# A gated cross-attention and soft-MoE kernel: opening and first turn in another order

### Which function is being tuned?

```python
# layer 1: x1 = x + tanh(g0) * (rmsnorm(layernorm(x)) @ W + b + depool(context)[token])
h = rmsnorm(layernorm(x), g_res) @ W_in + b_in
h_patch = rmsnorm(ctx, g_init)[..., :128]
s = decayed_scan(h_patch)                    # over the 77 patches
mask = zeros(4, 512).at[cumsum(lens) - 1].set(1)
x1 = x + tanh(g_xattn) * (s[clip(cumsum(mask) - 1, 0, 76)] + h)

# layer 2: soft mixture of experts
xn, sn = rmsnorm(layernorm(x1)), rmsnorm(slot_embeds)
logits = einsum('bnd,esd->bnes', xn, sn)
dispatch = softmax(logits, over tokens)      # D
combine = softmax(logits, over all slots)    # C
slots = einsum('bnd,bnes->besd', xn, dispatch)
eo = gelu(slots @ w1 + b1) @ w2 + b2
out = x1 + tanh(g_ffn) * einsum('bmd,bnm->bnd', eo, combine)
```

### What does the change do?

On the sync queue W is loaded ahead of the slot embeddings. The sums of squares of the slots come from bn_stats on VectorE (mean and variance, then three small operations) and no longer from a ScalarE square and a VectorE reduction. ScalarE squares the first context after copying x0's transpose and taking the tanh; GpSimd takes the root for x ahead of the one for the first context. ScalarE rounds the slot matrix (sn_hi) ahead of the patches of batches 1 to 3. On VectorE the marks of batches 1 and 2 and the statistics of batch 2 come later, the one-hot of batches 1 and 2 comes between the first two scaled logits of a turn. On TensorE product_W(1) and the logits (0,0) and (0,1) stand ahead of count(1) and the second decay product, and the logits (1,0) and (1,1) and count(2) stand between the transposes of C of batch 0. The number of keep_warm matmuls there falls from two to one, and two of the four products of x0's transpose with the identity go ahead of product_W(0).

```diff
--- before.py
+++ after.py
...
@@ -306,8 +309,8 @@
         @block.sync
         def _(sp):
             sp.dma_start(x_sb[:, 0, :], x[0].rearrange("(p t) d -> p (t d)", t=NT)).then_inc(ld_x[0], 16)
+            sp.dma_start(W_sb[:], WT_in).then_inc(ld["W"], 16)
             sp.dma_start(slot_raw[:], slot_embeds.rearrange("e s d -> (e s) d").rearrange("(j p) d -> p j d", p=P)).then_inc(ld["slots"], 16)
-            sp.dma_start(W_sb[:], WT_in).then_inc(ld["W"], 16)
             sp.dma_start(cst[:, C_FIRST:], small[:, C_FIRST:]).then_inc(ld["rest"], 16)
             sp.dma_start(ctx_sb[:, 1:, :], ctx_in[1:B].rearrange("b p d -> p b d")).then_inc(ld["ctx"], 16)
             for b in range(1, B):
@@ -390,7 +393,10 @@
                                         ALU.subtract).then_inc(w_lo_ready, 1)
 
             def ctx_scale(b0, b1_):
-                pool.wait_ge(s_ctxss, b1_)
+                if b0:
+                    pool.wait_ge(s_ctxss, b1_ - b0)
+                else:
+                    pool.wait_ge(s_ctxss0, 1)
                 nc.gpsimd.tensor_scalar(ctx_ms[:, b0:b1_], ctx_ss[:, b0:b1_], 1.0 / DG, RMS_EPS, ALU.mult, ALU.add).then_inc(s_ctxms, 1)
                 pool.wait_ge(s_ctxms, 1 if b1_ == 1 else 2)
                 pool.wait_ge(s_ctxone, 1)
@@ -405,9 +411,9 @@
 
             pool.wait_ge(ld["small"], 16)
             nc.gpsimd.tensor_tensor(gg_col[:], cols[:, V_NG:V_NG + 1], cols[:, V_SG:V_SG + 1], ALU.mult).then_inc(s_ggcol, 1)
+            scale1(0, 1)
             ctx_scale(0, 1)
             gains(0, 1)
-            scale1(0, 1)
             pool.wait_ge(s_slotms, 1)
             pow_half(slot_r[:], slot_ms[:], P, ET).then_inc(s_slotr, 1)
             pool.wait_ge(ld["slots"], 16)
@@ -423,10 +429,12 @@
             for b in range(B):
                 if b + 1 < B:
                     scale2(b + 1)
-                if b + 2 < B:
-                    scale1(b + 2, b + 3)
+                if b == 1:
+                    scale1(3, 4)
                 if b + 1 < B:
                     normalised(b + 1)
+                if b == 0:
+                    scale1(2, 3)
                 if b < B - 1:
                     shift(b, 0 if b < B - 2 else HALF)
                     if b + 2 < B:
@@ -447,7 +455,7 @@
 
             def square_ctx(b):
                 act.wait_ge(ld["ctx0"], 16)
-                nc.scalar.activation(ctx_sq[:, b, :], ctx_sb[0:PL, b, :], ACT.Square, accum_out=ctx_ss[:, b:b + 1]).then_inc(s_ctxss, 1)
+                nc.scalar.activation(ctx_sq[:, b, :], ctx_sb[0:PL, b, :], ACT.Square, accum_out=ctx_ss[:, b:b + 1]).then_inc(s_ctxss0, 1)
 
             def scaled_product(b):
 
@@ -509,13 +517,11 @@
 
             act.wait_ge(s_half, 1)
             nc.scalar.activation(gelu_try[:], half_neg[:, 0:1], ACT.Square).then_inc(s_table, 1)
-            square_ctx(0)
-            act.wait_ge(ld["slots"], 16)
-            nc.scalar.activation(s_sq, slot_raw[:].rearrange("p j d -> p (j d)"), ACT.Square).then_inc(s_ssq, 1)
             act.wait_ge(s_x0T, 1)
             nc.scalar.activation(xT[:, 0, :, :], pT[0][:].rearrange("p (t q) -> p t q", q=P), ACT.Copy).then_inc(s_xT0, 1)
             act.wait_ge(ld["small"], 16)
             nc.scalar.activation(tanh_g[:], cst[:, C_GATES:C_GATES + 2], ACT.Tanh).then_inc(s_tanh, 1)
+            square_ctx(0)
             act.wait_ge(s_Wcp, 1)
             act.wait_ge(s_tanh, 1)
             nc.scalar.activation(Wc[:], pL[0][:, 0:D], ACT.Copy, scale=tanh_g[:, 0:1]).then_inc(s_Wc, 1)
@@ -528,10 +534,10 @@
             act.wait_ge(s_ggcol, 1)
             nc.scalar.activation(slotT[:], pT[1][:], ACT.Copy, scale=gg_col[:, 0:1]).then_inc(s_slotTs, 1)
             round_x1T(0)
+            act.wait_ge(s_sn, 1)
+            nc.scalar.activation(sn_hi[:], pT[1][:], ACT.Copy, scale=-ROOT_D).then_inc(s_snhi, 1)
             for b in range(1, B):
                 patches(b)
-            act.wait_ge(s_sn, 1)
-            nc.scalar.activation(sn_hi[:], pT[1][:], ACT.Copy, scale=-ROOT_D).then_inc(s_snhi, 1)
             scaled_product(1)
             act.wait_ge(s_depp, 2)
             nc.scalar.activation(depool[:, 1:, :], pM[0:PL + 1, 0:(B - 1) * D].rearrange("p (b d) -> p b d", d=D), ACT.Copy,
@@ -719,9 +725,6 @@
             dve.wait_ge(s_bound, 1)
             nc.vector.tensor_scalar(inside[:], bound[:], 0.0, None, ALU.is_ge).then_inc(s_inside, 1)
             token_stats1(0)
-            dve.wait_ge(ld["W"], 16)
-            dve.wait_ge(ld["small"], 16)
-            nc.vector.tensor_scalar(Wg[:], W_sb[:], cols[:, V_GRES:V_GRES + 1], GAIN1, ALU.mult, ALU.mult).then_inc(s_Wg, 1)
             def repeated(b0, b1_):
 
                 dve.wait_ge(s_rows, 1)
@@ -736,34 +739,51 @@
                 dve.wait_ge(s_counts, 2 if b0 else 1)
 
             repeated(0, 1)
+            dve.wait_ge(ld["W"], 16)
+            dve.wait_ge(ld["small"], 16)
+            nc.vector.tensor_scalar(Wg[:], W_sb[:], cols[:, V_GRES:V_GRES + 1], GAIN1, ALU.mult, ALU.mult).then_inc(s_Wg, 1)
             dve.wait_ge(s_iota, 1)
             mark_begun(0)
-            dve.wait_ge(s_ssq, 1)
-            nc.vector.tensor_reduce(slot_ss[:], s_sq.rearrange("p (j d) -> p j d", j=ET), AX.X, ALU.add).then_inc(s_slotss, 1)
+
+            dve.wait_ge(ld["slots"], 16)
+            for k in range(ET // 2):
+                last = nc.vector.bn_stats(slot_stats[:, k, :], slot_raw[:, 2 * k:2 * k + 2, :].rearrange("p i d -> p d i"))
+            last.then_inc(s_slotst, 1)
+            dve.wait_ge(s_slotst, 1)
+            slot_mean = slot_stats[:].rearrange("p k (i s) -> p (k i) s", i=2)[:, :, 1]
+            slot_var = slot_stats[:].rearrange("p k (i s) -> p (k i) s", i=2)[:, :, 2]
+            nc.vector.tensor_tensor(slot_sq[:], slot_mean, slot_mean, ALU.mult).then_inc(s_slotsq, 1)
+            dve.wait_ge(s_slotsq, 1)
+            nc.vector.scalar_tensor_tensor(slot_ss[:], slot_var, 1.0 / D, slot_sq[:], ALU.mult, ALU.add).then_inc(s_slotss, 1)
             dve.wait_ge(s_slotss, 1)
-            nc.vector.tensor_scalar(slot_ms[:], slot_ss[:], NORM_FLOOR ** 2, 1.0 / D, ALU.max, ALU.mult).then_inc(s_slotms, 1)
+            nc.vector.tensor_scalar(slot_ms[:], slot_ss[:], NORM_FLOOR ** 2 / D, None, ALU.max).then_inc(s_slotms, 1)
             make_onehot(0)
             repeated(1, B)
             dve.wait_ge(ld["ctx"], 16)
-            for b in range(1, B):
+
+            def square_ctx(b):
                 nc.vector.scalar_tensor_tensor(ctx_sq[:, b, :], ctx_sb[0:PL, b, :], 1.0, ctx_sb[0:PL, b, :], ALU.mult, ALU.mult,
                                                accum_out=ctx_ss[:, b:b + 1]).then_inc(s_ctxss, 1)
+
+            square_ctx(1)
+            square_ctx(2)
             residual1(0)
             token_stats2(0)
-            mark_begun(1)
+            square_ctx(3)
             rest_x1T(0)
             token_stats1(1)
             dve.wait_ge(s_snhi, 1)
             nc.vector.scalar_tensor_tensor(sn_lo[:], pT[1][:], -ROOT_D, sn_hi[:].bitcast(F32), ALU.mult, ALU.subtract).then_inc(s_snlo, 1)
-            make_onehot(1)
-            mark_begun(2)
+            mark_begun(1)
 
             for b in range(B):
                 scaled_logits(b, 0)
+                if b < 2:
+                    make_onehot(b + 1)
                 scaled_logits(b, 1)
                 least_of_slots(b, 1)
-                if b + 2 < B:
-                    token_stats1(b + 2)
+                if b == 1:
+                    token_stats1(3)
                 if b + 1 < B:
                     residual1(b + 1)
                 scaled_logits(b, 2)
@@ -780,13 +800,19 @@
                     least_over_tokens(b)
                 if b:
                     out_slots(b - 1)
-                if b + 1 < B:
+                if b == 0:
+                    token_stats1(2)
+                    least_over_tokens(0)
+                    rest_x1T(1)
+                elif b + 1 < B:
                     rest_x1T(b + 1)
                     least_over_tokens(b)
+                if b == 0:
+                    mark_begun(2)
                 if 0 < b < B - 1:
                     rest_slotsT(b - 1)
-                if b + 2 < B:
-                    make_onehot(b + 2)
+                if b == 1:
+                    make_onehot(3)
                 if b == B - 2:
                     for t in range(HALF):
                         shift(b, t)
@@ -1006,16 +1032,18 @@
             pe.wait_ge(s_bf, 2)
             count(0)
             pe.wait_ge(s_xT0, 1)
+            for t in range(HALF):
+                mm(pR[:, t * D:(t + 1) * D], xT[:, 0, t, :], ident[:], start=(t == 0), stop=False)
             pe.wait_ge(s_Wc, 1)
             product_W(0)
             pe.wait_ge(ld["rest"], 16)
             pe.wait_ge(s_patch, 1)
             mm(pL[1][0:PL + 1, 0:D], cst[0:PL + 1, C_DEC:C_DEC + PL + 1], patch[:, 0, :], start=True, stop=True).then_inc(s_depp, 1)
-            for t in range(NT):
```

(36 more changed lines are left out.)

### Where does the old version spend its time?

One profiled execution on the slowest core, in us unless ns is written; L12 is line 12 of the kernel. 1 busy time (PEld: TensorE's weight loads), 2 busy tenths in 40 slices (PEclk: granted clock), 3 DMA queues, 4 the chain that ended last, 5 costly groups with the idle time before them and its releaser, 6 DMA issues.

```text
span 109.7 us, 2153 instructions
## 1 busy us (share of the span) xinstructions
PE 100.8 (92%) x766; PEld 89.6 (82%) x766; DVE 70.3 (64%) x182; ACT 59.1 (54%) x141; POOL 54.6 (50%) x71
## 2 busy tenths in 40 slices
PE   5979868958999899988999999999999999999990
PEld 2539446747879799787899899999999999999990
DVE  4597888995899849886897977474432134107251
ACT  1385449376776975968994794954445550000000
POOL 5169984889998949991899800013344000000000
PEclk9999999999999999999999999999999999999999
DMA  1999999980000000000000000000000000000431
GB/s 50 306 338 385 315 346 333 332 261 16 0 3 0 0 9 0 0 0 0 0 6 0 0 0 0 6 0 0 0 0 9 0 0 0 0 6 28 163 131 60
DMA packets 8644, 8.51 MB, mean 78 GB/s; under 512 B 770, under 2 KB 6202, under 8 KB 8634
## 3 DMA queue, kind: packets, MB, share of 16 engines
q1 hardware_dynamic: 8311, 8.28, 23.5%
q10 hardware_dynamic: 323, 0.10, 0.4%
HBM read 7.33 MB, written 1.05 MB: 76 GB/s over the span
## 4 chain that ended last, share of the span: by engine, by line
PE 61%; DVE 14%; POOL 10%; issue 4%; ACT 4%; DMA 3%; ACTq 1%; POOLq 0%
PE pM L1128 7%; PE pL L1150 7%; PE pU L1128 7%; PE pM L950 6%; PE pL L1116 5%; PE pL L903 4%; DVE negL L634 4%; PE pR L1150 3%; DMA cst<-in_small 3%; DVE cmin L645 3%; PE pV L1116 3%; POOL negL L379 2%; PE pR L1116 2%; PE pT L1165 2%; PE pL L964 2%
## 5 line engine op out<-in xcount | busy, mean ns | idle before, releaser
L389 POOL TENSOR_TENSOR w_lo<-w_sb,w_hi 128x512 fp32r<-128x512 f32 x8 | 10.2, 1276 | 16.8 <-DVE w_hi L811 12.8
L379 POOL TENSOR_TENSOR negL<-rows,negL 128x512 f32<-128x512 f32 x10 | 12.6, 1284 | 4.3 <-ACT rows L504 4.3
L634 DVE TENSOR_SCALAR_CACHE_REDUCE negL<-pL,c 128x512 f32<-128x512 f32 x16 | 11.7, 748 | 3.3 <-PE pL L903 3.2
L476 ACT ACTIVATE C<-negL,nmC 128x512 f32<-128x512 f32 x16 | 11.4, 715 | 2.5 <-DVE negL L634 2.5
L950 PEld LDWEIGHTS pM<-zs,negL 128*128 128x128 f32 x72 | 9.3, 191 | 2.1 <-ACT negL L488 1.7
L488 ACT ACTIVATE negL<-negL 128x512 f32<-128x512 f32 x15 | 9.4, 636 | 2.9 <-POOL negL L379 2.7
L950 PE MATMUL pM<-zs,negL 128*128 128x129 f32 x72 | 10.5, 282 | 0.3
L586 ACT ACTIVATE C<-pL,cst 128x256 f32<-128x256 f32 x16 | 6.8, 482 | 4.9 <-PE pL L1116 4.9
L915 PE MATMUL pT<-ident,C 128*128 128x128 f32 x64 | 9.1, 273 | 0.0
L498 ACT ACTIVATE CT<-pT 128x512 f32<-128x512 f32 x14 | 8.0, 605 | 2.0 <-PE pT L915 2.0
L345 POOL TENSOR_TENSOR c<-var,half_neg 128x4 f32<-128x4 f32 x8 | 8.3, 1040 | 0.7
(11 more groups left out here) (211 smaller groups left out, 260.9 us busy)
## 6 DMA issues: line engine op xcount, KB each, us to landing
w_sb<-in_L_ffn_w SPq DMA_DIRECT2D x16, 256.0 KB, 6.1
x_sb<-in_x SPq DMA_DIRECT2D x4, 256.0 KB, 5.6
xT<-in_xT SPq DMA_DIRECT2D x3, 256.0 KB, 6.1
out_y<-x_sb SPq DMA_DIRECT2D x3, 256.0 KB, 2.0
b_sb<-in_L_ffn_b SPq DMA_DIRECT2D x1, 512.0 KB, 7.4
slot_raw<-in_L_ffn_slot_embeds SPq DMA_DIRECT2D x1, 256.0 KB, 3.7
out_y<-x_sb SPq DMA_DIRECT2D x2, 128.0 KB, 1.7
CT<-in_ctx SPq DMA_DIRECT2D x1, 234.0 KB
```

What stands on the lines that cost most here:

```text
L379: nc.gpsimd.tensor_tensor(negL[:, b % 2, t, :], rows[:], negL[:, b % 2, t, :], ALU.subtract).then_inc(shifted, 1)
L389: nc.gpsimd.tensor_tensor(w1_lo[:, e % W_RING, :], w1_sb[:, e, :], w1_hi[:, e % W_RING, :].bitcast(F32), ALU.subtract).then_inc(w_lo_ready, 1)
L476: nc.scalar.activation(C[:, t, :], negL[:, b % 2, t, :], ACT.Exp, bias=nmC[:, b, t:t + 1], scale=-1.0, accum_out=sumC[:, b, t:t + 1]).then ...
L634: nc.vector.tensor_scalar(negL[:, b % 2, t, :], pL[t % 2][:], c2[:, b, t:t + 1], None, ALU.mult, ALU.min, accum_out=nmC[:, b, t:t + 1]).th ...
```

### How fast was the old version?

| | before |
|---|---|
| median of the timed runs | 111.39 us |
| profiled execution | 111.51 us, span 109.7 us |
| PE busy | 100.8 us (92%) |
| DVE busy | 70.3 us (64%) |
| ACT busy | 59.1 us (54%) |
| POOL busy | 54.6 us (50%) |
| granted TensorE clock | 1.00 |
| chain that ended last | PE 61%, DVE 14%, POOL 10%, issue 4%, ACT 4%, DMA 3% |

### What did the forecast say?

One long chain alternating between VectorE and TensorE was taken to set the end. 1.0 us won at the minima less 0.7 lost at the first slots was said to leave 0.3 to 0.5: 111.4 becomes 111.0 us, range 110.2 to 111.8.

### Did it help?

Change in run time: +1.4%.

The changed kernel took 113.17 us in the median (112.41 to 114.08, 11 runs) against 111.49 us for the kernel before (10 runs): ratio 1.0137, 95% interval 1.0100 to 1.0173. The forecast was 111.0 us, in a range of 110.2 to 111.8 us, so the time lies outside the range and on the other side of no change.

A forecast was written before the change was run, and what follows sets the result against it.

The forecast's parts named there:

- The 0.7 us lost in the turn: First turn: logits and count(2) ahead of the last C transposes hold back first exponential and slots, losing 0.7 us.
- The 1.0 us won at the minima: First turn: the transposes of the minima, which began at 24.18 us, should begin about 1.0 us earlier.
- 0.4 us reaching the residual of batch 1: Opening: of the logits' 1.6 us earlier start, about 0.4 us was to reach batch 1's residual.
- the first scaled logits, expected 1.6 us earlier: Opening: slot rounding ahead of patches and logits ahead of count(1) start them near 15.8 us, not 17.41.
- the shifts: GpSimd: the earlier shifts were said not to help, since ScalarE's order holds them.
- The moved statistics: VectorE: the third batch's statistics, 0.76 us, leave its never-idle stretch and run under the transposes of the minima.
- The stated way to a slower end: Late context square delays first patch, depool and residual 0.5 us; late C transposes delay first slots equally: 111.9 us.

The follow-up runs named there:

- the opening's part of the change alone: The kernel before with only the changes to the opening, the first turn wholly as before: 111.98 us, ratio 1.0020.
- the turn's part alone: The kernel before with batch 2's statistics, marks and GpSimd scale later, its one-hot between logits, TensorE's new first-turn order; opening unchanged: 111.66 us, ratio 1.0016.

### Why was the forecast wrong: a loss forecast rightly, and a gain that never came to pay it?

**The main cause.** The new order of the first turn costs 0.82 us between the residual of batch 1 (VectorE's addition that completes x1 of that batch) and the first slots, 0.70 us of it after the transposes of the minima. The gain that was to pay it, an earlier residual of batch 1, did not come, because the new opening delays what that residual waits for: at full clock it starts at 20.34 us, against 20.13 before. In sum that is 1.0 us (with matmuls filling TensorE's idle stretch, which kept its clock at full, the kernel took 112.60 us, ratio 1.0087). The TensorE clock makes the rest (113.17 us, ratio 1.0137): 0.56 us by the ratios.

**The 0.7 us lost in the turn: right.** The forecast held that logits and a count put ahead of the last transposes of C hold the first exponential of D and the first slots back by 0.7 us. From the minima's transposes to the first slots the kernel before takes 5.31 us and the kernel with the opening's part of the change alone 5.30; with the turn's part alone, and with both parts at full clock (idle stretch filled, fourth context square early, all squares early), it is 6.00 or 6.01. The wait is the one forecast: ScalarE's copy of the last transpose waits 0.56 us for TensorE in the changed kernel. From the first slots to the end each of these kernels takes 80.2 us, so what counts is when they start. Two things were left out. The turn's part loses another 0.12 us ahead of the minima's transposes (4.18 or 4.19 us from the residual, against 4.06 before and 4.08 with the opening alone); no run says why. And TensorE's order is not alone in holding the exponential. The diff also puts GpSimd's scale of batch 2 behind the products that normalise batch 1, which the description of the change does not say, and ScalarE has that batch's scaled product ahead of its last copies. With only TensorE's order put back the exponential still came 4.82 us after the minima's transposes, against 4.58 before and 5.33 with the idle stretch filled, and that scaled product waited 0.18 us for GpSimd. The first slots gained nothing there (112.71 us, ratio 1.0114, interval 1.0055 to 1.0174), since the late count held a product ahead of them.

**The 1.0 us won at the minima: wrong, and the step that failed.** The sum had 0.4 us reaching the residual of batch 1 and the rest of the 1.0 us from statistics moved off VectorE. The transposes of the minima came 0.53 us later instead (24.72 against 24.19), 0.34 later at full clock. The forecast took the first scaled logits, expected 1.6 us earlier, as the head of the chain. They did come 1.46 us earlier (15.95 against 17.41 us), but the residual of batch 1 hangs on another branch: squares of the contexts on VectorE, their scales on GpSimd, behind them in GpSimd's list the scale c1 of batch 1, then the scaled product and the depool copy on ScalarE, the depool product on TensorE. With the fourth square moved behind the statistics of x1, GpSimd's context scale started at 13.21 instead of 12.30 us, c1 at 16.19 instead of 15.31, the depool product at 18.93 instead of 18.36. With that one square put back early c1 started at 15.64 us, the depool product at 18.64, and the kernel took 112.01 us, ratio 1.0034 (1.0010 to 1.0057). The forecast had followed VectorE's and TensorE's lists and had taken up GpSimd's only for the shifts and for a late square of the first context. (Its sum, 1.0 won and 0.7 lost, leaves 0.3 us, not the 0.3 to 0.5 it gave.)

**The moved statistics saved nothing here.** Taking the third batch's statistics (0.76 us) off VectorE was counted as a gain. With the old opening it is one: with the turn's part alone the residual of batch 1 starts at 19.44 instead of 20.13 us, and the 0.82 us lost later eat it (ratio 1.0016, 0.9985 to 1.0046). Even where it is won in full, then, the turn's part does not pay for itself. With the new opening the depool product is late and VectorE idles for 1.22 us before that residual, so the 0.76 us mostly lengthen an idle time. With the new opening and the old turn, where the statistics fill that idle time, the wait is 0.24 us, the residual starts at 20.52 us, 0.18 later than with the idle stretch filled, and the kernel took 111.98 us, ratio 1.0020 (0.9981 to 1.0058). So two parts of ratio 1.002 each make 1.0087 at full clock and 1.0137 with its fall: together they claim the same idle time while the turn's loss stays due. By the ratios alone the two parts might add up to the 1.0087. The marks in the traces, one trace each, speak against it: at the residual the turn alone is 0.69 us early and the opening alone 0.39 us late, and both together are not 0.30 us early but 0.21 late. With 0.13 us up to the transposes and 0.70 us in the turn that gives the 1.0 us of span.

**The earlier slot chain brought a collision that was not foreseen.** GpSimd's slot product now starts at 9.0 to 9.7 us, against 10.16 in the kernel before, and runs into VectorE's context squares. With the idle stretch filled two squares lasted 1.2 us instead of 0.42 each, and the residual of batch 0 started at 11.53 us though its depool product, started at 9.57, takes 1.1 us. In the profiled execution of the changed kernel itself one square was caught (1.25 us), and there the residual waited for TensorE, not for the square. With the three squares put ahead, before GpSimd's products, they lasted 0.41 to 0.44 us, the residual of batch 1 started at 19.11 us, 1.02 before its old place, and the kernel took 111.32 us, ratio 0.9951 (0.9925 to 0.9977), that is half a per cent faster than before, with the turn's new order and its loss still in it. The Trainium skill, "SBUF — State Buffer", section "Who interferes with whom", says that VectorE and GpSimd share a pair of ports under an exclusive lock, and that a VectorE operation with both inputs in SBUF contends with GpSimd's reads. The traces agree for the products: the square has two SBUF inputs, and the blocked ones (9.23 to 10.46, 10.39 to 11.59) end only after the GpSimd product beside them (10.18, 11.32). They do not show it for every GpSimd operation: beside its power on 128x4 (9.00 to 10.02 us in the kernel before) the squares kept their 0.42 us.

**The clock was not in the forecast at all.** It was 1.00 in every slice before, and a slower case was priced only by late operations. The late depool copy left TensorE idle for 1.49 us up to 18.93 us, and from about 20.8 to 24.1 us the granted clock was 0.50, the lower of its two levels (1.2 GHz against 2.4). Six matmuls in the idle stretch kept it at full in all six runs. What the fall costs is known only roughly. The ratios say 0.56 us, with intervals that overlap; within the changed kernel the two executions at full clock are 0.8 us below the median of the ten others; and in the trace, from the residual of batch 1 to the first slots, it is 10.55 us with the fall and 10.19 without, 0.36 us. Behind the first slots both take 80.2 us. That trace is of the shortest of the ten, and where the others lost more no trace shows. The Trainium skill, "TensorE: Matmul & The Clock Gate", section "What's actually happening", says that the clock is gated between just these two levels by recent activity; the trace agrees. The fall is not certain, though: with the opening alone the same idle stretch of 1.48 us was there and the clock stayed at full in four of ten executions. Nor is a lower clock new: four of forty executions of the kernel before, run beside the variants, had a mean of 0.97 to 0.983 and took 113.5 to 115.7 us; no trace shows where they fell.

**The stated way to a slower end: half right.** It named the late square of the first context delaying the first patch, and the turn's loss, 111.9 us. The turn's loss was there; the square that mattered was that of the fourth context. With the idle stretch filled the first depool product, which needs that patch, started at 9.57 us, against 9.82 before; in the changed kernel's own profile it was 10.16, where TensorE's transposes of x0 ran longer.

What stays open: how much of the 0.39 us by which the first residual came later in the profiled execution (11.31 against 10.92) is the change's. TensorE's transposes of x0 took 1.06 us there and 0.60 us in the profile before, but both lengths occur among the variants, with the old opening too. The new opening with all squares early and the old turn, which by these marks should be the fastest, was not run.

### What carries over to other kernels?

Before an early start is counted as a gain, follow every input of the next join back through each engine's list, the slow helper engine too: an instruction of 0.4 us moved on one engine set the start of a product two engines away. Work moved into idle time pays once, and two changes that claim the same idle time do not add up. An idle stretch of TensorE newly made in a dense kernel must be priced with the clock that follows it, and an operation moved earlier must be looked at beside what it will now run next to.

### What did the runs show of the hardware that was not expected?

- A VectorE product of 77x256 with both inputs in SBUF lasts 0.40 to 0.44 us alone, and 1.18 to 1.27 us when it starts beside a GpSimd product of 128x512 or 78x384. When it starts beside GpSimd's power on 128x4 (1.02 to 1.20 us long) it stays at 0.41 to 0.44 us.
- A TensorE idle stretch of 1.49 us was followed, 1.9 us after work had begun again, by 3.3 us at half clock in the profiled execution, and nine of the eleven others have the same mean clock; with an idle stretch of 0.67 us the clock stayed at full in nine of ten.
- The four transposes of x0 at about 5 us took 0.60 to 0.67 us in some executions and 1.06 us in others, and a 128x512 matmul in bf16 just behind them 0.38 or 0.63 us; five such matmuls took 2.3 us at 1.18 us in every execution, and 1.24 us at 17.72 us with the idle stretch filled. The clock row says 1.00 in all these places: so early in a trace it does not fit the lengths of like matmuls, and those are what to compare.
